# First three turned weights in slots of their own, later loads of W_fx and W_out, and the last tile's steps placed elsewhere among DVE's passes

## The chip, the cores and the metric

The kernel runs on one core of a Trainium2 chip. A core has five engines that run their own instruction lists and meet only at semaphores: PE (TensorE, matrix products into PSUM), DVE (VectorE), ACT (ScalarE), POOL (GpSimd) and SP (SyncE, which here issues DMAs). The metric is the device time of one execution in microseconds.

## The reference, cut to what matters

```
x = x + gnn(layernorm(x), edges)      # 3125 nodes, 256 features, 53125 edges
x = x + ffn(layernorm(x))

sage(x):  xp  = relu(x @ Wp + bp)
          out = mean over in-edges of xp[src] @ Wl + bl + x @ Wr
          return out / norm(out, per row)
gnn(x) = sage2(relu(sage1(x)))

ffn(x):   fx = x @ W_fx + b_fx;  xm = x @ W_x + b_x        # 8 heads of 64
          w  = softmax((xm @ W_slice + b_slice) / clip(temp), over 64 slices)
          token = (fx^T w) / (sum over nodes of w + 1e-5)     # 8 x 64 x 64
          o = softmax(q k^T * scale) v,  q, k, v = token @ W_q, W_k, W_v
          return (o spread back over the nodes by w) @ W_out + b_out
```

## The kernel before

The 3125 nodes are 25 tiles of 125 rows. The edges become a dense 3125 x 3125 matrix of counts in f16 (`adj`), so each layer's sum over edges is 25 products per tile on PE (`add_source`, L936). Stages, in order: tables and layer 1's projections, layer 1's sums with the building of `adj`, layer 2's sums, the slice stage, a short stage on the 64 tokens per head, and the outputs.

**Layer 2 and the slice stage overlap.** Tiles 0 to 15 (`FREED` = 16) are summed alone. From tile 16 on, PE does one sum of layer 2 (25 products) and one pass of the slice stage in turn. After tile 24 (`LAST`), passes 7 to 31 of the slice stage run alone. The four accumulators of layer 2's sums are the PSUM banks that the slices gather into, so no gathering begins until the last tile's sums are read out.

**One pass p of the slice stage**, engine by engine, each in program order:
- PE: `gather_slices(p - 7)` (`LAG` = 7; L1034, L1035 with the high halves of the weights, L1040 with the low ones), `logits(p)` (L1025, L1026), `turn_f(p + 1)` (L1015).
- DVE: `softmax(p)` (L1842 maximum, L1845 subtraction), `sums(p - 1)` (L1850 sum, L1851, L1852 reciprocal), `normed(p + 3)` (L1834).
- ACT: `f_turned(p)` (L1379, which PE's logits wait for), `weight_highs(p - 4)` (L1398), `row_highs(p + 2)` (L1389, waits for DVE's `normed`), `exps(p - 1)` (L1383).
- POOL: `quotient(p - 2)` (L782), `weight_lows(p - 4)` (L789), `row_lows(p + 2)` (L774).
- SP: a DMA transpose of one tile's weights, high and low halves together (L571), and the load of a tile of x1 that is needed later (`load_f`, L429).

The halves of the weights lie in a ring of `R` = 4 slots, `f_wp`. So `weight_highs(t)` waits until the transpose of tile t - 4 has landed (`wT_in`). The transposes write to `w_tr`, which lies over columns of `adj` that layer 2's sums still read. So SP waits for the end of these sums first:

```
            sp.wait_ge(agg_done[1], T)
            sp.dma_start(wfx, W_fx.rearrange("(k p) c -> p k c", p=P)).then_inc(mid_w_in, 16)
            sp.dma_start(wo, W_out.rearrange("(k p) c -> p k c", p=P)).then_inc(mid_w_in, 16)
            for t in range(T):
                sp.wait_ge(wl_ready, min(t + 1, LAST))
```

**The tail of layer 2** is mixed into DVE's list. `combine(1, ch, j, n)` (L1706) reads a tile's sums out of PSUM. ACT squares them (L1297) for the row norm. `finish(1, ch, 4)` normalises four tiles, adds the residual (L1729) and takes statistics (L1738). `moments` (L1793 to L1799, seven instructions on a few columns) turns statistics into variances, ACT's `stds` takes their roots (L1356, with a change of ACT's function table before and after), and `inverses` (L1803) inverts them. For tile 24, `finish(1, 6, 1)` is in pass 9, `moments(20, 25)` in pass 10, `stds` in ACT's pass 12, `inverses` in pass 14. The result is first needed by `normed(20)` in pass 17.

The order on each engine is written out by hand; nothing reorders it.

Of the kernel before, what the change touches and what calls it, by code (L numbers as in the profile page):

```python
# [14 lines left out]
P = 128  # L15
# [25 lines left out]
def bass_gnn_ffn_kernel(nc, x, src, dst, Wp1, bp1, Wl1, bl1, Wr1, Wp2, bp2, Wl2, bl2, Wr2,  # L41
# [58 lines left out]
    FREED = CT * (CH - 2)  # L100
    LAG, WEIGHT_LAG = 7, 4
    X_SLOTS, HALF_SLOTS, E_SLOTS = 3, LAG + 3, 3
# [18 lines left out]
    with ExitStack() as ctx:  # L121
# [53 lines left out]
        class Runs:  # L175
# [4 lines left out]

            def take(self, shape, dt=F32):
                n = 1
                for s in shape[1:]:
                    n *= s
                words = n if dt in (F32, I32) else (n + 1) // 2
                words = (words + 1) // 2 * 2
                run = next(run for run in self.rows if run[1] + words <= self.limit)
                part = Region(self.base[:, run[0] * self.width + run[1]:run[0] * self.width + self.limit], self.limit - run[1])
                run[1] += words
                return part.take(shape, dt)  # L190

# [108 lines left out]
        whole, late_rows = r.base, range(-(-r.at // row_words), T)  # L300
        r = Runs(whole, late_rows, row_words, 0, FREED // 2 * TN)
        f_wp = [r.take([P, 2, HG], F16) for _ in range(R)]
        f_wh, f_wl = [w[0:TN, 0, :] for w in f_wp], [w[0:TN, 1, :] for w in f_wp]
# [8 lines left out]
        bfx4 = r.take([P, HG])  # L312
        g_blocks = r.take([P, PAIRS, P])
        v_blocks = r.take([P, PAIRS, P])
        a_blocks = r.take([P, PAIRS, P])
        ident16 = r.take([P, P], F16)
# [21 lines left out]

        r = Runs(whole, late_rows, row_words, FREED // 2 * TN, row_words)
        y_in = [r.take([TN, C]) for _ in range(R)]  # L340
        y_o = [r.take([TN, C]) for _ in range(R)]
# [84 lines left out]
        def _(sp):  # L426
# [125 lines left out]
            sp.dma_start(wk, W_k).then_inc(qk_in, 16)  # L552
            sp.wait_ge(mid_clear, 8)
            for k in range(PAIRS):
# [8 lines left out]
            load_f(R + LAG - 1)  # L563
            sp.wait_ge(agg_done[1], T)
            sp.dma_start(wfx, W_fx.rearrange("(k p) c -> p k c", p=P)).then_inc(mid_w_in, 16)
            sp.dma_start(wo, W_out.rearrange("(k p) c -> p k c", p=P)).then_inc(mid_w_in, 16)
            for t in range(T):
                sp.wait_ge(wl_ready, min(t + 1, LAST))
                if t == LAST:
                    sp.wait_ge(mid_dve, BY_DVE["last_low"])  # L570
                sp.dma_start_transpose(w_tr[:, :, t * P:(t + 1) * P], f_wp[t % R].rearrange("p h c -> p (h c)")).then_inc(wT_in[t % R], 16)  # L571
                if t + R + LAG == EARLIER:
                    for j in range(CT):
                        sp.wait_ge(x1_stored[j], 16 * CH)
# [21 lines left out]
        def _(pool):  # L596
# [204 lines left out]
            for j in range(CT):  # L801
                store_x1(FREED - CT + j, j)
            for cleared in (bfx4, wv_two, g_two, g_blocks, v_blocks, a_blocks, bo, nr4):
                pool.memset(cleared, 0.0).then_inc(mid_clear, 1)
            pool.memset(f_first_row, 0.0).then_inc(mid_clear, 1)
            pool.wait_ge(mid_clear, 9)
            pool.memset(f_first_row[0:1, 0:G], 1.0).then_inc(mid_clear, 1)
# [6 lines left out]
            for p in range(CT, LAST + WEIGHT_LAG):  # L814
                slice_pass(p)
                if p == 2 * CT - 1:
                    for j in range(CT):
                        store_x1(EARLIER + j, j)
                if p == LAG + 4:
                    store_x1(LAST, 0)  # L820


        @block.tensor
        def _(pe):
# [310 lines left out]
            pe.wait_ge(mid_w_in, 16 * (PAIRS + 5))  # L1135
            pe.wait_ge(mid_clear, 10)

# [63 lines left out]
            def outputs(t, j):  # L1201
                if not isinstance(t, int) or t >= R:
                    pe.wait_ge(out_ready, t - R + 1)
                terms = [(a, b, k) for k in range(PAIRS) for a, b in ((0, 0), (0, 1), (1, 0))]
                for a, b, k in terms:
                    last = pe.matmul(ps[0:TN, j, 0:C], w_tr[:, a * PAIRS + k, bass.ds(P * t, TN)], t_half[:, b, k, :],  # L1206
                                     start=(a, b, k) == terms[0], stop=(a, b, k) == terms[-1])
                last.then_inc(out_done, 1)
# [13 lines left out]
        def _(act):  # L1222
# [177 lines left out]
            def slice_pass(p):  # L1400
                if p == 2 * CT:
                    squares(1, LAST, 0)
                if p < T:
                    f_turned(p)
                if p < 2 * CT:
                    squares(1, FREED + p, p % CT)
                if p == CT - 1:
                    norms(1, CH - 2, CT)
                if p == 2 * CT - 1:
                    norms(1, CH - 1, CT)  # L1410
                    stds(FREED - CT, EARLIER, 2)
                if WEIGHT_LAG <= p < T + WEIGHT_LAG:
                    weight_highs(p - WEIGHT_LAG)
                if p + 2 < T:
                    row_highs(p + 2)
                if 1 <= p <= T:
                    exps(p - 1)
                if p == LAG + 2:
                    norms(1, CH, 1)
                if p == LAG + 5:  # L1420
                    stds(EARLIER, T, 3)
# [19 lines left out]
            for half, name in enumerate(("low", "high")):  # L1441
                act.wait_ge(mid_pe, BY_PE[f"tok_{name}"])
                act.activation(tokT[TOP, 2 * half:2 * half + 2, :], ps[TOP, 2 + half, 0:2 * P].rearrange("p (k g) -> p k g", g=P)[:, :, 0:G],
                               ACT.Copy).then_inc(mid_act, 1)
            act.wait_ge(mid_clear, 8)
            top_blocks("gT", (4, 5), g_blocks)
# [30 lines left out]
        def _(dve):  # L1477
# [234 lines left out]

            def finish(k, ch, tiles):

                dve.wait_ge(nrm_ready[k], ch + 1)
                c.link(dve.tensor_scalar(nrm[:, 0:tiles], nrm[:, 0:tiles], EPS_NORM, None, ALU.max))
                c.link(dve.reciprocal(inv[:, 0:tiles], nrm[:, 0:tiles]))
# [6 lines left out]
                for j in range(tiles):  # L1724
                    if k == 0:
                        dve.tensor_scalar(o_t[:, j, :], o_t[:, j, :], inv[:, j:j + 1], 0.0, ALU.mult, ALU.max).then_inc(h_ready, 1)
                    else:
                        dve.wait_ge(res_loaded[j], LOADED * (ch + 1))
                        dve.scalar_tensor_tensor(out=o_t[:, j, :], in0=o_t[:, j, :], scalar=inv[:, j:j + 1], in1=x_res[:, j, :],  # L1729
                                                 op0=ALU.mult, op1=ALU.add).then_inc(x1_ready, 1)  # L1730
                        if j > 0:
                            row_stats(ch, j - 1)
                if k == 1:
                    row_stats(ch, tiles - 1)

# [129 lines left out]
            def slice_pass(p):  # L1865
# [9 lines left out]
                if p == LAG + 2:  # L1875
                    dve.wait_ge(mid_pe, BY_PE["g"])
                    dve.wait_ge(mid_clear, 8)
# [9 lines left out]
            for n in range(FREED, LAST):  # L1887
# [5 lines left out]
                if n == EARLIER + 1:  # L1893
                    moments(FREED - CT, EARLIER)
            finish(1, CH - 1, CT)
            combine(1, CH, 0, LAST)
            for p in range(LAG, T + 1):
                slice_pass(p)
                if p == LAG:
                    inverses(FREED - CT, EARLIER, 2)  # L1900
                if p == LAG + 2:
                    finish(1, CH, 1)
                if p == LAG + 3:
                    moments(EARLIER, T)
                if p == LAG + 7:
                    inverses(EARLIER, T, 3)
# [23 lines left out]
            for half, name in enumerate(("low", "high")):  # L1930
                dve.wait_ge(mid_pe, BY_PE[f"tok_{name}"])
                dve.tensor_copy(tokT[BOTTOM, 2 * half:2 * half + 2, :],
                                ps[BOTTOM, 2 + half, 0:2 * P].rearrange("p (k g) -> p k g", g=P)[:, :, G:2 * G]).then_inc(mid_dve, 1)
            bottom_blocks("gT", (4, 5), g_blocks)
            bottom_blocks("vT", (7, 0), v_blocks)
# [62 lines left out]
```

## Time and profile before

| | |
|---|---|
| median of 3 runs | 637.48 us (634.0 to 638.15) |
| the profiled execution | 637.89 us, of which the span shown by the trace is 636.1 us |
| PE busy in the span | 598.8 us (94%) |
| DVE, ACT, POOL busy | 375.8, 285.2, 144.4 us |
| mean granted clock of PE | 0.981 |
| chain of work that ended last | PE 85%, DVE 7% |

Times of rows are microseconds from the span's start. The chain of work is followed back from the last instruction, so time on it is time that the end depends on. A granted clock of 1.00 is PE's full 2.4 GHz; half of it is its lower level, 1.2 GHz.

### The profile page before, as it was taken

How to read it: one execution, taken by the hardware profiler on the slowest of the kernel's cores; microseconds unless marked ns; L12 is line 12 of the kernel's file. 1: busy time of each engine (PE TensorE's matmuls, PEld its weight loads, DVE VectorE, ACT ScalarE, POOL GpSimd, SP SyncE). 2: the span in 40 equal slices, each digit the busy share in tenths (PEclk: the TensorE clock that was granted, in tenths of full speed). 3: DMA queues.
4: the chain of work that ended last, by engine and by line, in shares of the span. 5: the costliest groups of instructions: out<-in, count | busy, mean ns of one | idle time of the engine just before them, and what ended most of it. 6: DMA issues, size and time to landing. Idle time of an engine off the chain costs nothing.

```text
span 636.1 us, 13282 instructions
## 1 busy us (share of the span) xinstructions
PE 598.8 (94%) x3806; PEld 445.6 (70%) x3806; DVE 375.8 (59%) x1038; ACT 285.2 (45%) x636; POOL 144.4 (23%) x202
## 2 busy tenths in 40 slices
PE   3988989899999999999999999999999986999898
PEld 2866868667777777777777766666666654777798
DVE  2848957777676576665742214333557868796432
ACT  2324656677676676666653201011244536663300
POOL 3184020000011011010111201101514446786000
PEclk9879998999999999999999999999999989999999
DMA  6232361300111110111111763113424095456165
GB/s 151 82 81 90 83 77 42 107 2 27 32 51 36 40 46 27 48 40 32 50 39 43 187 163 93 49 52 97 142 66 115 2 201 119 107 92 119 48 193 164
DMA packets 69767, 51.41 MB, mean 81 GB/s; under 512 B 35851, under 2 KB 66434, under 8 KB 69654
## 3 DMA queue, kind: packets, MB, share of 16 engines
q1 hardware_dynamic: 60699, 36.29, 23.1%
q0 software_dynamic: 5168, 11.31, 7.3%
q10 hardware_dynamic: 3850, 3.20, 1.6%
q8 instruction: 26, 0.43, 0.3%
q14 instruction: 24, 0.19, 0.1%
HBM read 27.63 MB, written 16.54 MB: 69 GB/s over the span
## 4 chain that ended last, share of the span: by engine, by line
PE 85%; DVE 7%; issue 2%; DMA 2%; SPq 2%; ACT 1%; DVEq 0%; ACTq 0%
PE ps L936 41%; PE ps L854 6%; PE ps L840 6%; PE ps L846 6%; PE ps L874 6%; PE ps L1206 5%; PE ps L1025 5%; DMA work<-in_x 2%; PE ps L1034 2%; PE ps L1035 2%; PE ps L1040 2%; PE ps L830 1%; SPq L429 1%; PE ps L1026 1%; PE ps L1015 1%
## 5 line engine op out<-in xcount | busy, mean ns | idle before, releaser
L936 PE MATMUL ps<-y,adj 125*125 125x512 f16 x1250 | 303.3, 379 | 1.7 <-ACT adj L1267 1.7
L936 PEld LDWEIGHTS ps<-y,adj 125*125 125x125 f16 (+1 forms) x1250 | 159.8, 136 | 75.4 <-ACT adj L1267 1.9
L1267 ACT ACTIVATE adj<-ps 128x500 f16<-128x500 f32 (+1 forms) x156 | 117.6, 758 | 58.6 <-PE ps L874 57.8
L1706 DVE SCALAR_TENSOR_TENSOR work<-ps,rcnt,work 125x256 f32<-125x256 f32 x100 | 48.2, 482 | 77.3 <-PE ps L936 55.1
L1537 DVE TENSOR_TENSOR work<-work,low_t 128x512 f16<-128x512 f16 x157 | 66.0, 421 | 23.9 <-PE ps L874 21.9
L874 PEld LDWEIGHTS ps<-work 128*128 128x128 f16 x628 | 49.4, 98 | 29.7 <-DVE work L1538 0.7
L729 POOL DMA_DIRECT2D y_scratch<-work x24 | 12.9, 537 | 248.0 <-DVE work L1505 248.0
L1538 DVE TENSOR_TENSOR work<-work,key_t 128x500 f16<-128x500 f16 x157 | 64.7, 412 | 0.0
L1297 ACT ACTIVATE ps<-work 125x256 f32<-125x256 f32 x50 | 20.3, 406 | 93.8 <-DVE work L1706 93.8
L874 PE MATMUL ps<-work 128*128 128x125 f16 x628 | 62.3, 221 | 0.1
L854 PE MATMUL ps<-wl,work 128*125 128x256 f32 x200 | 54.3, 395 | 6.1 <-DVE y L1505 5.6
L840 PEld LDWEIGHTS ps<-work,wp 128*128 128x128 f32 x400 | 55.3, 203 | 4.0 <-ACT work L1231 0.8
L840 PE MATMUL ps<-work,wp 128*128 128x125 f32 x400 | 56.5, 287 | 0.6 <-ACT work L1231 0.6
L846 PE MATMUL ps<-wr,work 128*125 128x256 f32 x200 | 53.7, 393 | 0.0
L1511 DVE TENSOR_TENSOR work<-ps,bias_l 125x256 f32<-125x256 f32 x50 | 20.8, 416 | 50.0 <-PE ps L846 43.6
L854 PEld LDWEIGHTS ps<-wl,work 128*125 128x125 f32 x200 | 35.5, 191 | 13.0 <-issue 6.8
L1025 PE MATMUL ps<-adj 128*125 128x512 f16 x150 | 37.5, 386 | 5.8 <-ACT adj L1379 5.7
L1238 ACT ACTIVATE work<-ps,bias_p 128x125 f32<-128x125 f32 x100 | 31.0, 362 | 25.0 <-PE ps L840 24.9
L846 PEld LDWEIGHTS ps<-wr,work 128*125 128x125 f32 x200 | 35.5, 198 | 3.3
L782 POOL TENSOR_TENSOR adj<-adj 125x512 f32<-125x512 f32 x24 | 26.4, 1102 | 41.8 <-DVE adj L1852 41.8
L1206 PE MATMUL ps<-y,adj 128*125 128x256 f16 x300 | 33.0, 273 | 1.1 <-DVE y L1950 1.1
L1206 PEld LDWEIGHTS ps<-y,adj 128*125 (+1 forms) x300 | 32.7, 137 | 1.5 <-DVE y L1950 1.5
(207 smaller groups left out, 690.5 us busy)
## 6 DMA issues: line engine op xcount, KB each, us to landing
work<-in_x SPq DMA_DIRECT2D x50, 112.0 KB
work<-xr_scratch SPq DMA_DIRECT2D x50, 112.0 KB
adj<-x_scratch SPq DMA_DIRECT2D x50, 112.0 KB
xr_scratch<-work POOLq DMA_DIRECT2D x25, 125.0 KB, 2.3
x_scratch<-work POOLq DMA_DIRECT2D x25, 125.0 KB, 2.2
y_scratch<-work POOLq DMA_DIRECT2D x24, 125.0 KB, 2.2
xr_scratch<-work SPq DMA_DIRECT2D x25, 112.0 KB
out<-adj ACTq DMA_DIRECT2D x25, 112.0 KB
```

The lines of the kernel that those rows point to most:

```text
L840: last = pe.matmul(ps[:, 5, mc * TN:(mc + 1) * TN], wp[:, kc, mc * P:(mc + 1) * P], hT[:, par, kc, :], start=(kc == 0), stop=(kc == 1))
L846: last = pe.matmul(ps[0:TN, 7, 0:C], hT[:, par, kc, :], wr[:, kc, :], start=(kc == 0), stop=(kc == 1))
L854: last = pe.matmul(ps[0:TN, 6, 0:C], xpT[:, par, kc, :], wl[:, kc, :], start=(kc == 0), stop=(kc == 1))
L874: last = pe.matmul(ps[:, bank, a * KEYS:(a + 1) * KEYS], oh_low[:, slot * 2 + a // 2, :, a % 2], oh_key[:, slot * 2 + a // 2, :, a % 2], s ...
L936: last = pe.matmul(ps[0:TN, j % AGG_BANKS[k], :], adj[0:TN, t, bass.ds(TN * n, TN)], y[0:TN, t, :], start=(t == 0), stop=(t == LAST))
L1025: pe.matmul(to, f_xT[t % 2][:, a, kc, :], wxs[b][:, kc, :], start=(kc + a + b == 0), stop=False)
L1206: last = pe.matmul(ps[0:TN, j, 0:C], w_tr[:, a * PAIRS + k, bass.ds(P * t, TN)], t_half[:, b, k, :], start=(a, b, k) == terms[0], stop=(a, ...
L1238: last = act.activation(xpT[:, par, mc, :], ps[:, 5, mc * TN:(mc + 1) * TN], ACT.Relu, bias=bias_p[:, mc:mc + 1])
L1267: act.activation(adj[:, :, bass.ds(g * SUB * D5, SUB * D5)].rearrange("p s (q d) -> p q s d", q=SUB), ps[:, BANK[q % GC], 0:SUB * KEYS].re ...
L1537: dve.tensor_tensor(oh_low[:, pairs], iota_low.unsqueeze(1).to_broadcast(to[0]), one[0], ALU.is_equal)
L1538: dve.tensor_tensor(oh_key[:, pairs], iota_key.unsqueeze(1).to_broadcast(to[1]), one[1], ALU.is_equal).then_inc(oh_ready, 1)
L1706: last = dve.scalar_tensor_tensor(out=o, in0=ps[0:TN, j % AGG_BANKS[k], half * C:(half + 1) * C], scalar=rcnt[0:TN, bass.ds(n, 1)], in1=o, ...
```

## The change

- `w_first`: three slots of their own for the turned weights of tiles 0, 1 and 2, in columns of `adj` that are free since tile 15. SP issues their transposes as soon as the halves are ready; the wait for the end of layer 2's sums now stands ahead of the fourth. The outputs read these three tiles from there.
- To make room, `g_blocks`, `v_blocks` and `a_blocks` move to columns that are free only after layer 2's sums. POOL clears them after its last pass instead of before its first. The counts of `mid_clear` that others wait for follow.
- SP issues the loads of W_fx and W_out ahead of the transpose of tile 14, no longer ahead of that of tile 0.
- DVE's `finish` of tiles 20 to 23 is cut in two: two tiles, then `combine` of tile 24, then the other two.
- The `moments` of tiles 20 to 24 move from pass 10 to 12, ACT's `stds` from 12 to 14, `inverses` from 14 to 16.

```
-    LAG, WEIGHT_LAG = 7, 4
+    LAG, WEIGHT_LAG, EARLY_TURNS = 7, 4, 3
...
+        w_first = [r.take([P, 2 * PAIRS, P], F16, 8) for _ in range(EARLY_TURNS)]
...
+        def turned_weights(t, tokens):
+            if isinstance(t, int) and t < EARLY_TURNS:
+                return w_first[t][:, :, 0:tokens]
+            return w_tr[:, :, bass.ds(P * t, tokens)]
...
-            sp.wait_ge(agg_done[1], T)
-            sp.dma_start(wfx, W_fx.rearrange("(k p) c -> p k c", p=P)).then_inc(mid_w_in, 16)
-            sp.dma_start(wo, W_out.rearrange("(k p) c -> p k c", p=P)).then_inc(mid_w_in, 16)
             for t in range(T):
+                if t == EARLY_TURNS:
+                    sp.wait_ge(agg_done[1], T)
+                if t == 2 * LAG:
+                    sp.dma_start(wfx, W_fx.rearrange("(k p) c -> p k c", p=P)).then_inc(mid_w_in, 16)
+                    sp.dma_start(wo, W_out.rearrange("(k p) c -> p k c", p=P)).then_inc(mid_w_in, 16)
                 sp.wait_ge(wl_ready, min(t + 1, LAST))
...
-            finish(1, CH - 1, CT)
+            finish(1, CH - 1, CT, range(0, 2))
             combine(1, CH, 0, LAST)
+            finish(1, CH - 1, CT, range(2, CT))
...
-                if p == LAG + 3:
+                if p == LAG + 5:
                     moments(EARLIER, T)
```

SP, before: the load of tile 10 of x1, then the two weight loads behind the wait for layer 2's sums, then the first transpose.

```order
L429 DMA adj<-x1_scratch 112x256 [waits f_xn_ready]
L429 DMA adj<-x1_scratch 13x256
L565 DMA y<-in_W_fx 128x2x512 [waits agg_done1]
L566 DMA y<-in_W_out 128x4x256
L571 DMA_TRANSPOSE adj<-adj 128x8x128 [waits wl_ready]
```

SP, after: the same load, three transposes with their loads (one is shown), the fourth with the wait; further on, the last load of x1 and the two weight loads.

```order
L439 DMA adj<-x1_scratch 112x256 [waits f_xn_ready]
L439 DMA adj<-x1_scratch 13x256
L583 DMA_TRANSPOSE adj<-adj 128x8x128 [waits wl_ready]
...
L583 DMA_TRANSPOSE adj<-adj 128x8x128 [waits wl_ready,agg_done1]
...
L439 DMA adj<-x1_scratch 112x256 [waits f_xn_ready,x1_stored0]
...
L578 DMA y<-in_W_fx 128x2x512
L579 DMA y<-in_W_out 128x4x256
L583 DMA_TRANSPOSE adj<-adj 128x8x128 [waits wl_ready] x10
```

The wait for layer 2's sums has moved behind three transposes, and the two weight loads behind fourteen.

DVE, before, at the end of layer 2: `finish` of tiles 20 to 23 (L1729, L1738), `combine` of tile 24 (L1706), and the start of pass 7 (L1842).

```order
L1717 RECIPROCAL work<-work 125x4
L1729 SCALAR_TENSOR_TENSOR work<-work 125x256 x2
L1738 BN_STATS stats<-work 125x6
...
L1738 BN_STATS stats<-work 125x6 x2
L1706 SCALAR_TENSOR_TENSOR work<-ps,rcnt,work 125x256 x2
L1842 TENSOR_REDUCE adj<-ps 125x8
```

DVE, after, at the same place (L1745 and L1754 are `finish`, L1720 is `combine`, L1858 the start of pass 7).

```order
L1732 RECIPROCAL work<-work 125x4
L1745 SCALAR_TENSOR_TENSOR work<-work 125x256 x2
L1754 BN_STATS stats<-work 125x6 x2
L1720 SCALAR_TENSOR_TENSOR work<-ps,rcnt,work 125x256 x2
L1745 SCALAR_TENSOR_TENSOR work<-work 125x256 x2
L1754 BN_STATS stats<-work 125x6 x2
L1858 TENSOR_REDUCE adj<-ps 125x8
```

`combine` of tile 24 now stands ahead of two of the four residual sums and two of the four statistics.

## Rows read from the trace of the kernel before

**Rows 1.** Windows: us, busy of PE, PEld, DVE, ACT, POOL, PEclk, DMA share, GB/s.

```profile
512.70:516.30 3.60, 3.60 (x20) 2.55 (x18) 1.65 (x6) 0.00 (x0) 1.11 (x1) 0.53 1.12 284
...
539.20:543.50 4.30, 4.30 (x20) 2.80 (x21) 1.86 (x3) 3.78 (x6) 2.34 (x3) 0.61 0.72 151
```

**Rows 2.** Timeline of PE: start, us, instruction, idle before it and its releaser.

```profile
509.78 0.39 PE L1015 MATMUL ps<-adj 125*128 125x125 f16 x4
512.25 0.28 PE L1034 MATMUL ps<-adj 125*128 125x257 f16 x1 [2.09 <-ACT ps L1297]
...
521.11 1.51 PE L1025 MATMUL ps<-adj 128*125 128x512 f16 x6 [0.98 <-ACT adj L1379]
...
539.19 1.95 PE L1025 MATMUL ps<-adj 128*125 128x512 f16 x6 [4.29 <-ACT adj L1379]
...
543.96 1.46 PE L1025 MATMUL ps<-adj 128*125 128x512 f16 x6
...
548.76 0.27 PE L1034 MATMUL ps<-adj 125*128 125x257 f16 x1
...
550.08 1.46 PE L1025 MATMUL ps<-adj 128*125 128x512 f16 x6
...
591.92 0.46 PE L1170 MATMUL ps<-adj 128*128 128x128 f32 x2 [0.26 <-DVE adj L1932]
```

**Rows 3.** Timeline of DVE at the end of layer 2.

```profile
508.57 0.42 DVE L1738 BATCH_NORM_STATS2 stats<-work 125x6 f32<-125x256 f32 x1
...
510.68 0.98 DVE L1706 SCALAR_TENSOR_TENSOR work<-ps,rcnt,work 125x256 f32<-125x256 f32 x2
```

**Rows 4.** Timeline of ACT.

```profile
511.69 0.39 ACT L1297 ACTIVATE ps<-work 125x256 f32<-125x256 f32 x1 [3.26 <-DVE work L1706]
...
519.13 0.63 ACT L1398 ACTIVATE adj<-adj 125x512 f16<-125x512 f32 x1 [6.46 <-DMA adj<-adj]
...
537.16 1.28 ACT L1356 ACT_TABLE_LOAD   x1
...
568.67 0.62 ACT L1398 ACTIVATE adj<-adj 125x512 f16<-125x512 f32 x1
570.49 0.42 ACT L1389 ACTIVATE adj<-adj 125x257 f16<-125x257 f32 x1 [1.20 <-DVE adj L1834]
```

**Rows 5.** Timeline of DVE in passes 8 to 11.

```profile
518.35 0.69 DVE L1842 TENSOR_REDUCE adj<-ps 125x8 f32<-125x512 f32 x1 [3.93 <-PE ps L1026]
...
522.88 0.69 DVE L1842 TENSOR_REDUCE adj<-ps 125x8 f32<-125x512 f32 x1 [0.50 <-PE ps L1026]
...
527.39 0.69 DVE L1842 TENSOR_REDUCE adj<-ps 125x8 f32<-125x512 f32 x1
...
530.05 1.01 DVE L1793 TENSOR_TENSOR work<-stats 125x5 f32<-125x5 f32 x1
...
532.95 0.17 DVE L1797 TENSOR_TENSOR work<-work 125x5 f32<-125x5 f32 x1
...
533.43 0.68 DVE L1842 TENSOR_REDUCE adj<-ps 125x8 f32<-125x512 f32 x1
```

**Rows 6.** Timeline of POOL: clearing, the first low halves, pass 11, the last low halves.

```profile
455.95 2.63 POOL L804 MEMSET adj<- 128x512 f32 x8
...
489.65 1.09 POOL L789 TENSOR_TENSOR adj<-adj 125x512 f16<-125x512 f32 x1
...
529.92 1.11 POOL L782 TENSOR_TENSOR adj<-adj 125x512 f32<-125x512 f32 x1 [1.44 <-DVE adj L1852]
...
580.31 3.77 POOL L789 TENSOR_TENSOR adj<-adj 125x512 f16<-125x512 f32 x3
```

**Rows 7.** Timeline of SP's issues.

```profile
488.83 0.91 SPq L429 DMA_DIRECT2D adj<-x_scratch  x2
508.46 0.40 SPq L565 DMA_DIRECT2D y<-in_W_fx  x1
...
559.06 0.96 SPq L429 DMA_DIRECT2D adj<-x_scratch  x2
```

More of the change, by code:

```diff
@@ L179, in __init__, with take @@
                 self.base, self.width, self.start, self.limit, self.rows = base, width, start, limit, [[s, start] for s in rows]
-            def take(self, shape, dt=F32):
+            def take(self, shape, dt=F32, align=1):
                 n = 1
@@ L186, in take @@
                 words = (words + 1) // 2 * 2
[L187 to L190, printed above, removed]
+                for run in self.rows:
+                    at = run[0] * self.width + run[1]
+                    at += -at % align
+                    end = run[0] * self.width + self.limit
+                    if at + words <= end:
+                        run[1] = at + words - run[0] * self.width
+                        return Region(self.base[:, at:end], end - at).take(shape, dt)
+                assert False, (words, self.rows)
         def over_work():
@@ L312, in bass_gnn_ffn_kernel @@
         bfx4 = r.take([P, HG])
-        g_blocks = r.take([P, PAIRS, P])
-        v_blocks = r.take([P, PAIRS, P])
-        a_blocks = r.take([P, PAIRS, P])
         ident16 = r.take([P, P], F16)
@@ L339, in bass_gnn_ffn_kernel @@
         r = Runs(whole, late_rows, row_words, FREED // 2 * TN, row_words)
+        g_blocks = r.take([P, PAIRS, P])
+        v_blocks = r.take([P, PAIRS, P])
+        a_blocks = r.take([P, PAIRS, P])
         y_in = [r.take([TN, C]) for _ in range(R)]
@@ L552, in _ @@
             sp.dma_start(wk, W_k).then_inc(qk_in, 16)
-            sp.wait_ge(mid_clear, 8)
+            sp.wait_ge(mid_clear, 3)
             for k in range(PAIRS):
@@ L570, in _ @@
                     sp.wait_ge(mid_dve, BY_DVE["last_low"])
-                sp.dma_start_transpose(w_tr[:, :, t * P:(t + 1) * P], f_wp[t % R].rearrange("p h c -> p (h c)")).then_inc(wT_in[t % R], 16)
+                sp.dma_start_transpose(turned_weights(t, P), f_wp[t % R].rearrange("p h c -> p (h c)")).then_inc(wT_in[t % R], 16)
                 if t + R + LAG == EARLIER:
@@ L802, in _ @@
                 store_x1(FREED - CT + j, j)
-            for cleared in (bfx4, wv_two, g_two, g_blocks, v_blocks, a_blocks, bo, nr4):
+            for cleared in (bfx4, wv_two, bo, g_two, nr4):
                 pool.memset(cleared, 0.0).then_inc(mid_clear, 1)
             pool.memset(f_first_row, 0.0).then_inc(mid_clear, 1)
-            pool.wait_ge(mid_clear, 9)
+            pool.wait_ge(mid_clear, 6)
             pool.memset(f_first_row[0:1, 0:G], 1.0).then_inc(mid_clear, 1)
@@ L820, in _ @@
                     store_x1(LAST, 0)
+            for cleared in (g_blocks, v_blocks, a_blocks):
+                pool.memset(cleared, 0.0).then_inc(mid_clear, 1)
         @block.tensor
@@ L1135, in _ @@
             pe.wait_ge(mid_w_in, 16 * (PAIRS + 5))
-            pe.wait_ge(mid_clear, 10)
+            pe.wait_ge(mid_clear, 7)
             def turn_s(k, banks):
@@ L1205, in outputs @@
                 for a, b, k in terms:
-                    last = pe.matmul(ps[0:TN, j, 0:C], w_tr[:, a * PAIRS + k, bass.ds(P * t, TN)], t_half[:, b, k, :],
+                    last = pe.matmul(ps[0:TN, j, 0:C], turned_weights(t, TN)[:, a * PAIRS + k, :], t_half[:, b, k, :],
                                      start=(a, b, k) == terms[0], stop=(a, b, k) == terms[-1])
@@ L1419, in slice_pass @@
                     norms(1, CH, 1)
-                if p == LAG + 5:
+                if p == LAG + 7:
                     stds(EARLIER, T, 3)
@@ L1444, in _ @@
                                ACT.Copy).then_inc(mid_act, 1)
-            act.wait_ge(mid_clear, 8)
+            act.wait_ge(mid_clear, 10)
             top_blocks("gT", (4, 5), g_blocks)
@@ L1711, in combine, with finish @@
                 last.then_inc(o_ready[k], 1)
[L1713 to L1717, printed above, removed]
+            def finish(k, ch, tiles, part=None):
+                if part is None or part.start == 0:
+                    dve.wait_ge(nrm_ready[k], ch + 1)
+                    c.link(dve.tensor_scalar(nrm[:, 0:tiles], nrm[:, 0:tiles], EPS_NORM, None, ALU.max))
+                    c.link(dve.reciprocal(inv[:, 0:tiles], nrm[:, 0:tiles]))
+                part = part or range(tiles)
                 if k == 1 and tiles == 1:
@@ L1723, in finish @@
                     return
-                for j in range(tiles):
+                for j in part:
                     if k == 0:
@@ L1730, in finish @@
                                                  op0=ALU.mult, op1=ALU.add).then_inc(x1_ready, 1)
-                        if j > 0:
+                        if j > part.start:
                             row_stats(ch, j - 1)
                 if k == 1:
-                    row_stats(ch, tiles - 1)
+                    row_stats(ch, part.stop - 1)
             def row_stats(ch, j):
@@ L1876, in slice_pass @@
                     dve.wait_ge(mid_pe, BY_PE["g"])
-                    dve.wait_ge(mid_clear, 8)
+                    dve.wait_ge(mid_clear, 5)
                     for part in (TOP, BOTTOM):
@@ L1902, in _ @@
                     finish(1, CH, 1)
-                if p == LAG + 3:
+                if p == LAG + 5:
                     moments(EARLIER, T)
-                if p == LAG + 7:
+                if p == LAG + 9:
                     inverses(EARLIER, T, 3)
@@ L1933, in _ @@
                                 ps[BOTTOM, 2 + half, 0:2 * P].rearrange("p (k g) -> p k g", g=P)[:, :, G:2 * G]).then_inc(mid_dve, 1)
+            dve.wait_ge(mid_clear, 10)
             bottom_blocks("gT", (4, 5), g_blocks)
```

## The prediction

> **What bounds the kernel now.** I read the chain of work first. It is PE nearly everywhere; only two stretches of the second half leave it, both where layer 2 ends and the slice stage goes on alone. Then the timeline of PE from 505 to 552 us, for its holes. There are three that matter [rows 2]. PE ends pass 7 with the turns that start at 509.78 and resumes at 512.25, 2.09 us idle, released by ACT's square of tile 24. It waits 0.98 us at 521.11 and 4.29 us at 539.19, both times for ACT's copy of the turned tile. Two of the holes cost again afterwards, because the granted clock falls: it is 0.53 from 512.70 to 516.30 and 0.61 from 539.20 to 543.50 [rows 1], so that PE works at its lower level for much of these 3.6 and 4.3 us. After the hole of 0.98 us no such fall shows. With the waits and the clock taken together, some 11 us are at stake; after 544 us PE is full until the gathers end.
>
> Then, for each hole, the engine named as releaser. Hole one: ACT squares at 511.69, having waited 3.26 us for DVE's `combine` [rows 4], which stood at 510.68 behind all of `finish` [rows 3]. Hole two: ACT's `weight_highs(4)` waited 6.46 us for the transpose of tile 0 and began at 519.13 [rows 4], while the two weight loads ahead of it on SP's queue were issued at 508.46 [rows 7]. ACT is in order, so everything behind it was late. Hole three has another cause. From 522.88 to 533.43 DVE does not stop [rows 5]: pass 9 with tile 24's `finish`, then pass 10, then `moments`, which take 533.43 - 530.05 = 3.38 us. PE's logits of pass 13 start at 539.19, that is 9.14 us after `moments` began: 3.38 us, one DVE pass, ACT's two copies and exponentials, and a table load for `stds` (1.28 us at 537.16 [rows 4]).
>
> **The change part by part.**
>
> *`combine` of tile 24 earlier.* After the two residual sums DVE is at 508.57 [rows 3]; two statistics of at most 0.42 us each bring `combine` to about 509.3 instead of 510.68. Layer 2's sums are finished by then (SP saw them by 508.46 [rows 7]). From `combine` to PE's restart the trace has 512.25 - 510.68 = 1.57 us, so PE restarts at 510.85, 1.4 us earlier, after a hole of about 0.85 us. The nearest row to that is 0.98 us without a fall of the clock, the other is 2.09 us with one; I take none. The 3.6 us at 0.53 then give back 3.6 x 0.47 = 1.7 us (bounds 0 and 1.7). The rest of `finish` follows `combine`, so DVE begins pass 7 when it did before, and its logits are waiting already.
>
> *Three transposes early.* SP is through its loads of layer 2 by 488.83 + 0.91 us [rows 7] and the first low halves are ready at 489.65 + 1.09 us [rows 6], so tile 0's transpose goes out near 490.8 and nothing is queued behind it that anyone lacks. `weight_highs(4)` finds it landed; the 6.46 us vanish, and with them the 0.98 us of hole two. Behind the new wait, ahead of the fourth transpose, stands the load of tile 14 of x1, which `normed` uses only in pass 11.
>
> *Where DVE then stands.* The gap from PE's logits to DVE's pass is 522.88 - 521.11 = 1.77 us. A gather is 550.08 - 548.76 = 1.32 us, a whole pass (550.08 - 543.96) / 2 = 3.06 us, so logits and turns are 1.74 us [rows 2, 5]. From 510.85 PE does three gathers and one pair of logits and turns, 5.7 us, and two small turns that I put at 0.2 us: logits of pass 9 at 516.7, DVE's pass 9 at 518.5 instead of 522.88. That is 4.4 us won, and all of the gain that I find.
>
> *`moments` two passes later.* Before, DVE was not behind when `moments` began: pass 11's logits were about ready. Moving them takes nothing off DVE and gives it no idle time to hide them in; a plain DVE pass is 530.05 - 527.39 = 2.66 us against PE's 3.06 us, but with POOL's interference and the way through ACT the slack per pass is some tenths. Pass 9 with its extras is 527.39 - 522.88 = 4.51 us. So after the change `moments` begin at the earliest at 518.5 + 4.51 + 3 x 2.66 = 531.0; I add 0.4 us for short waits for PE, 531.4. As `stds` moved by two passes too, the same 9.14 us follow, and PE's logits of pass 15 start at 540.5. PE itself would have been there at 516.7 + 6 x 3.06 = 535.1. **So hole three comes back at pass 15**, with about 4.3 us in one piece and 1.1 us of shorter waits before it. The clock falls again as it did at 4.29 us: from 539.19 to 543.96 the pass took 4.77 us. Logits of pass 16 then start at 540.5 + 4.8 = 545.3; before, at 550.08. **The gain there is 4.8 us**, and the passes that follow are the same in both kernels.
>
> *What the seven instructions of `moments` cost.* The first lasts 1.01 us and ends with POOL's quotient, which ran from 529.92 for 1.11 us; a like one without POOL lasts 0.17 us [rows 5, 6]. Alone, the seven would take about 1.3 us, 2.0 us less. After the change POOL's quotient starts at the same point of a pass, so I keep 3.38 us and hold 1.3 for the range. The Trainium skill, SBUF — State Buffer, section "Who interferes with whom", says that a VectorE instruction with two inputs in SBUF and a GpSimd one that reads SBUF shut each other out, and that whoever issues first keeps the port for its whole instruction. The trace agrees here (1.01 us against 0.17 us); by that rule the moved instructions pay 3.38 us or 1.3 us according to which engine is ahead in pass 12.
>
> *W_fx and W_out.* They are issued after the load that stands at 559.06 + 0.96 us [rows 7] and ahead of tile 14's transpose, which `weight_highs(18)` needs at 568.67. Behind that, ACT waits for DVE until 570.49 in any case, so a landing up to 569.87 (570.49 less its 0.62 us) costs nothing [rows 4]. In the trace, loads and first transpose together took from 508.46 to 519.13, 10.67 us, with the stores of four tiles in flight beside them; here that would end at 570.7, 0.8 us too late. Without those stores I take 0, bounds 0 and 0.8 us. The Trainium skill, DMA: Bandwidth & Descriptors, section "Bandwidth", has 6.15 us for 1 MB into SBUF; an estimate from that page would end the loads at 566.2 and cost nothing. No row shows these loads alone.
>
> *Clears.* Eight clears took 2.63 us [rows 6], so three are 1.0 us. At the start POOL waited for ACT behind them, so nothing is won. At the end they follow POOL's last low halves (580.31 + 3.77 us), and the blocks are first written after PE's products of 591.92 [rows 2]: 6.8 us of cover. Reading the first three tiles' weights from other slots changes no instruction of the outputs. Both: 0.
>
> **Sum.** Of the profiled execution's 637.89 us, 4.8 us go: 633.1. That execution lies 0.4 us above the median of the runs, so I predict 632.7 us.
>
> **The rivals.**
>
> *The moved `moments` cost less.* If POOL is not ahead of them in pass 12, they take 1.3 us and hole three is 2.3 us; if the clock then stays up, another 1.7 us (4.77 against 3.06) are kept. That is 4.8 + 2.0 = 6.8 to 8.5 us: 630.7 to 629.0. For it: DVE and POOL shift against each other in the new place. Against: in rows 5 and 6 POOL starts on the reciprocal that DVE has just made, and that order stays. 0.20.
>
> *The spread does what its name says* and pass 12 finds DVE idle: hole three and its clock both go, 4.8 + 4.3 + 1.7 = 10.8 us, 626.7. Against: DVE has no 3.4 us to spare before pass 17. 0.04.
>
> *The clock falls at the restart all the same.* 1.7 us are not won: 634.4. For it: 0.85 us is an idle stretch right ahead of it. 0.12.
>
> *The change does not do what it says:* DVE, not the transposes, paced passes 8 and 9, and all comes out as before, 637.5. Against: DVE waited 3.93 us for PE at 518.35 [rows 5]. 0.08.
>
> *Slower: the weight loads hold up the transposes.* They share SP's queue with the transposes of tiles 14 to 17. From a landing 4.8 us past 569.87 on, 14.6 us after the issue, the gain is gone; if the 10.67 us doubled, tile 14 would land at 581.4, 11.5 us late, and the time would be 644. Against: half of that was seen even beside the stores. 0.04.
>
> **How the numbers follow.** The forecast keeps 0.52. A change of under 1% (6.4 us) is about what a measurement of this kernel can tell from none. Faster by more needs under 631.1: the first two rivals, and a little of the forecast's own spread, 0.27. Slower by over 1% is the last rival, 0.04. The rest, 0.69, is within 1%. The range goes from the first rival's better end, 628.8, to 637.2, which takes in the restart's clock, 0.8 us for the loads and most of the no-change case.
>
> **What would show it.** Right: PE's hole after pass 7 under 1 us with the granted clock at 1.00 behind it; no wait of ACT for a transpose near 519; DVE's pass 9 near 518.5; no hole over 1 us ahead of pass 13, but one of about 4.3 us ahead of the logits of pass 15, with `moments` taking over 3 us; no late `weight_highs(18)`. Wrong: no hole at pass 15, or a wait for a transpose after the weight loads.

## The result and the profile after

The changed kernel takes 633.03 us (median of 20 runs, 630.19 to 635.23), the kernel before 636.3 us beside it (20 runs, 633.32 to 638.15). The ratio is 0.9952, 95% interval 0.9937 to 0.9967: about 3.1 us less (2.1 to 4.0), within 1%. The profiled execution took 633.19 us with a span of 631.3 us and a mean granted clock of 0.984; that of before 637.89, 636.1 and 0.981.

The spans differ by 4.8 us, just the forecast, but not all of that is the change's. POOL's timelines, first before and then after, already stand 1.23 us apart near 204 us, ahead of every instruction that the diff touches:

```profile
204.84 0.53 POOL L729 DMA_DIRECT2D y_scratch<-work  x1 [8.94 <-DVE work L1505]
```

```profile
203.61 0.53 POOL L741 DMA_DIRECT2D y_scratch<-work  x1 [8.94 <-DVE work L1519]
```

DVE's pass 6 begins 1.22 us earlier in the new profile, so the fewer clears and the first transposes, which lie in between, won and lost nothing up to there. I therefore measure a **stage time**: from the start of pass 6 on DVE to DVE's first instruction after the last gathers. The next two lines are DVE's timeline before, the fence behind them the same after.

```profile
502.84 0.69 DVE L1842 TENSOR_REDUCE adj<-ps 125x8 f32<-125x512 f32 x1 [0.51 <-PE ps L1026]
...
586.13 0.16 DVE L1911 TENSOR_SCALAR adj<-ps 128x4 f32<-128x4 f32 x1 [1.50 <-PE ps L1040]
```

```profile
501.62 0.69 DVE L1858 TENSOR_REDUCE adj<-ps 125x8 f32<-125x512 f32 x1 [0.51 <-PE ps L1040]
...
507.95 0.98 DVE L1720 SCALAR_TENSOR_TENSOR work<-ps,rcnt,work 125x256 f32<-125x256 f32 x2
...
517.28 0.69 DVE L1858 TENSOR_REDUCE adj<-ps 125x8 f32<-125x512 f32 x1 [0.39 <-PE ps L1040]
...
530.75 1.01 DVE L1809 TENSOR_TENSOR work<-stats 125x5 f32<-125x5 f32 x1
...
534.13 0.68 DVE L1858 TENSOR_REDUCE adj<-ps 125x8 f32<-125x512 f32 x1
...
581.39 0.16 DVE L1928 TENSOR_SCALAR adj<-ps 128x4 f32<-128x4 f32 x1 [1.48 <-PE ps L1054]
```

The stage took 83.29 us before and takes 79.77 us now: 3.52 us won. The other 1.22 us were there ahead of it; at the kernel's start the same stretch shows PE's clock lower in the profile of before. The two fences are windows of before and of after (columns as in [rows 1]).

```profile
30.00:40.00 10.00, 10.00 (x42) 7.48 (x41) 2.97 (x12) 1.94 (x6) 7.31 (x7) 0.58 0.19 45
```

```profile
30.00:40.00 10.00, 10.00 (x52) 7.63 (x52) 3.61 (x13) 2.33 (x7) 7.29 (x6) 0.67 0.21 53
...
509.50:518.00 8.50, 8.47 (x67) 6.43 (x68) 7.06 (x18) 4.36 (x9) 5.38 (x7) 1.00 0.51 128
...
539.85:545.50 5.65, 5.62 (x23) 3.59 (x24) 2.23 (x5) 3.82 (x6) 2.46 (x3) 0.53 0.57 116
```

The lower two stand behind the first and the third hole. PE's timeline after shows the holes, which answer to [rows 2]:

```profile
509.53 0.28 PE L1048 MATMUL ps<-adj 125*128 125x257 f16 x1 [0.58 <-ACT ps L1311]
...
519.72 1.51 PE L1039 MATMUL ps<-adj 128*125 128x512 f16 x6 [0.57 <-ACT adj L1393]
...
539.88 2.82 PE L1039 MATMUL ps<-adj 128*125 128x512 f16 x6 [4.28 <-ACT adj L1393]
...
545.54 1.46 PE L1039 MATMUL ps<-adj 128*125 128x512 f16 x6
```

Hole one shrank from 2.09 to 0.58 us, and the clock behind it is 1.00 instead of 0.53. The 0.98 us of hole two, at pass 9, are gone; the 0.57 us at 519.72 stand at pass 10, where the kernel before waited 0.46 us. Hole three is back at pass 15 with 4.28 us and the clock behind it is 0.53; that pass takes 545.54 - 539.88 = 5.66 us. The timelines of ACT, POOL and SP after, in one order of time, answer to [rows 4], [rows 6] and [rows 7]:

```profile
489.60 1.37 SPq L583 DMA_TRANSPOSE adj<-adj  x1
...
511.11 0.63 ACT L1412 ACTIVATE adj<-adj 125x512 f16<-125x512 f32 x1 [1.16 <-issue]
...
530.62 1.11 POOL L794 TENSOR_TENSOR adj<-adj 125x512 f32<-125x512 f32 x1 [0.35 <-DVE adj L1868]
...
537.85 1.28 ACT L1370 ACT_TABLE_LOAD   x1
...
555.37 0.41 SPq L578 DMA_DIRECT2D y<-in_W_fx  x1
...
563.87 0.62 ACT L1412 ACTIVATE adj<-adj 125x512 f16<-125x512 f32 x1
...
579.29 1.45 POOL L834 MEMSET adj<- 128x512 f32 x3
```

`weight_highs` finds its transpose landed at 511.11 (tile 4) and, after the weight loads, at 563.87 (tile 18): neither waits for a DMA. The first transpose goes out at 489.60, and no transpose of this trace took more than 5.3 us from issue to landing. POOL's clears now end at 579.29 + 1.45 = 580.74, ahead of the stage's end.

### The profile page after: what moved, and what is told of

The parts are those of the page before. It is cut to its first block and busy times, and to the rows that moved or that the text cites. A ratio compares the mean times of both kernels' runs of the same rounds, so it can differ in the third digit from the quotient of the medians.

```text
span 631.3 us, 13284 instructions
## 1 busy us (share of the span) xinstructions
PE 597.1 (95%) x3806; PEld 444.9 (70%) x3806; DVE 374.8 (59%) x1038; ACT 285.6 (45%) x636; POOL 144.6 (23%) x202
## 5 line engine op out<-in xcount | busy, mean ns | idle before, releaser
L1720 DVE SCALAR_TENSOR_TENSOR work<-ps,rcnt,work 125x256 f32<-125x256 f32 x100 | 48.2, 482 | 76.4 <-PE ps L950 42.8
L741 POOL DMA_DIRECT2D y_scratch<-work x24 | 12.9, 537 | 247.9 <-DVE work L1519 247.9
L868 PE MATMUL ps<-wl,work 128*125 128x256 f32 x200 | 56.1, 405 | 5.4 <-DVE y L1519 4.9
L860 PE MATMUL ps<-wr,work 128*125 128x256 f32 x200 | 52.3, 385 | 0.0
L860 PEld LDWEIGHTS ps<-wr,work 128*125 128x125 f32 x200 | 34.2, 191 | 3.0
L794 POOL TENSOR_TENSOR adj<-adj 125x512 f32<-125x512 f32 x24 | 26.4, 1100 | 42.3 <-DVE adj L1868 42.3
```

Of the source, the lines that this page charges most:

```text
L860: last = pe.matmul(ps[0:TN, 7, 0:C], hT[:, par, kc, :], wr[:, kc, :], start=(kc == 0), stop=(kc == 1))
L868: last = pe.matmul(ps[0:TN, 6, 0:C], xpT[:, par, kc, :], wl[:, kc, :], start=(kc == 0), stop=(kc == 1))
L1720: last = dve.scalar_tensor_tensor(out=o, in0=ps[0:TN, j % AGG_BANKS[k], half * C:(half + 1) * C], scalar=rcnt[0:TN, bass.ds(n, 1)], in1=o, ...
```

## The experiments

My theory: the earlier `combine` and a free SP queue win the front of the stage; hole three is set by DVE's `moments` with POOL beside them and by `stds`' table load, wherever they stand; how much the clock takes behind it is a matter of the execution. Rivals: the early transposes are what wins; the place of `moments` matters; the weight loads' new place matters.

All results in one table. "Pass" is PE's pass behind hole three, from logits to logits; "rest" is the stage time without it, which takes the varying clock behind that hole out. Many of the intervals overlap, so small differences are read from the stages. Each experiment has 4 to 12 runs but one traced execution, so stage, holes and pass are single values. "Holes" are those at PE's restart, the longer of those at passes 9 and 10 (pass 9 in before and e_both_back, pass 10 in the others), and hole three. Four stages came out up to 0.8 us below the range expected (e_weights_front, e_combine_back, e_moments_back, e_no_stds); in the first three the pass of 4.51 to 4.71 us against after's 5.66 us accounts for it.

| kernel | median, before beside it (us) | ratio, 95% interval | stage | holes | pass | rest |
|---|---|---|---|---|---|---|
| before | | 1 | 83.29 | 2.09, 0.98, 4.29 | 4.77 | 78.52 |
| after | 633.03, 636.3 | 0.9952 [0.9937, 0.9967] | 79.77 | 0.58, 0.57, 4.28 | 5.66 | 74.11 |
| e_turns_back | 634.1, 637.58 | 0.9951 [0.993, 0.9973] | 80.13 | 0.56, 0.57, 4.28 | 6.04 | 74.09 |
| e_weights_front | 633.88, 637.08 | 0.9952 [0.9927, 0.9977] | 78.76 | 0.59, 0.57, 4.28 | 4.56 | 74.20 |
| e_both_back | 636.97, 637.77 | 0.9977 [0.9947, 1.0007] | 83.87 | 0.59, 3.10, 4.27 | 4.78 | 79.09 |
| e_combine_back | 635.15, 637.58 | 0.997 [0.9945, 0.9994] | 81.81 | 2.03, 0.57, 4.27 | 4.51 | 77.30 |
| e_moments_back | 632.98, 637.58 | 0.9935 [0.9914, 0.9956] | 78.95 | 0.51, 0.57, 4.28 | 4.71 | 74.24 |
| e_spread | 631.69, 637.08 | 0.992 [0.9887, 0.9954] | 78.33 | 0.48, 0.57, 2.57 | 4.80 | 73.53 |
| e_no_stds | 629.11, 637.08 | 0.9879 [0.9837, 0.9922] | 75.81 | 0.59, 0.57, 2.76 | 3.11 | 72.70 |
| e_aggr | 628.64, 637.58 | 0.9865 [0.9834, 0.9896] | 74.52 | 0.58, 0.56, 1.44 | 3.25 | 71.27 |
| e_aggr_alone | 632.45, 637.77 | 0.9905 [0.9872, 0.9938] | 78.44 | 2.02, 0.46, 1.49 | 3.25 | 75.19 |
| e_best | 630.35, 637.77 | 0.9869 [0.9832, 0.9906] | 75.17 | 0.59, 0.48, 1.59 | 3.11 | 72.06 |

**e_turns_back**: the wait for layer 2's sums ahead of all transposes again, the weight loads still late.

```
-                if t == EARLY_TURNS:
+                if t == 0:
                     sp.wait_ge(agg_done[1], T)
```

> The changed kernel, with the wait for the end of layer 2's sums ahead of the first transpose again; the weight loads stay behind tile 13's. The yardstick of all these runs is the slice stage: from the start of DVE's pass 6 to DVE's first instruction after the gathers, 83.3 us before, 79.8 us after the change. Theory: hole two came from the loads of W_fx and W_out ahead of the first transpose, which are gone here, so tile 0's transpose lands about 3 to 5 us after 508 and the stage stays at 79.8 to 80.5 us. Rival: the early issue itself is what frees ACT; then weight_highs(4) waits some us again, PE waits about 1 us, and the stage is 81 us or more.

ACT now waits for the transposes, as its timeline shows:

```profile
513.27 0.63 ACT L1412 ACTIVATE adj<-adj 125x512 f16<-125x512 f32 x1 [2.13 <-DMA adj<-adj]
...
517.27 0.63 ACT L1412 ACTIVATE adj<-adj 125x512 f16<-125x512 f32 x1 [1.39 <-DMA adj<-adj]
```

Nobody waits for ACT then: the rest is 74.09 against 74.11 us. The early transposes by themselves win nothing once no load stands ahead of them.

**e_weights_front**: the weight loads right behind the wait at the fourth transpose.

```
                 if t == EARLY_TURNS:
                     sp.wait_ge(agg_done[1], T)
-                if t == 2 * LAG:
                     sp.dma_start(wfx, ...)
...
```

> The changed kernel, with the loads of W_fx and W_out back at the end of layer 2's sums, now ahead of the fourth transpose. Theory: tile 3's transpose lands near 518, and weight_highs(7) needs it only near 522; the stage stays at 79.5 to 80.3 us. Rival: the loads at this place cost PE about 1 us as before; 81 us.

The ratio is that of after. In stage time PE's logits of pass 15 come at 38.26 us, as in after, and the rests differ by 0.09 us. What differs is the clock behind a hole of the same length; the timeline and the window of PE:

```profile
539.93 2.82 PE L1038 MATMUL ps<-adj 128*125 128x512 f16 x6 [4.28 <-ACT adj L1392]
```

```profile
539.90:544.50 4.60, 4.57 (x24) 3.00 (x25) 1.32 (x3) 3.82 (x6) 2.46 (x3) 0.67 0.68 142
```

**e_both_back**: both edits of SP's queue undone, so that wait and loads stand ahead of the first transpose as they did before, with `combine` early.

```
-                if t == EARLY_TURNS:
+                if t == 0:
                     sp.wait_ge(agg_done[1], T)
-                if t == 2 * LAG:
                     sp.dma_start(wfx, ...)
...
```

> The changed kernel, with both of SP's edits undone: the weight loads stand ahead of the first transpose again, and all of it behind the end of layer 2's sums. The earlier combine and the later moments stay. Theory: each of SP's two edits alone was enough, and without either the transpose of tile 0 lands near 519 again while PE now arrives at the logits of pass 9 some 4 us earlier than before the change; so hole two grows to about 4 us, the clock falls behind it, and the earlier combine is eaten up: 82.5 to 85 us for the stage. Rival: hole two is 1 us as before the change; 80.5 to 81 us.

The wait of before is back, at 6.90 us on ACT, and the hole is larger than before, 3.10 us against 0.98. In stage time (pass 6 starts at 502.05 here) PE was ready for pass 9 at 519.26 - 3.10 - 502.05 = 14.11 us, against 521.11 - 0.98 - 502.84 = 17.29 us before. That is 3.2 us sooner, while ACT, released by the transpose, began only 1.1 us sooner (15.23 against 16.29 us). The clock falls behind this hole. ACT's and PE's timelines and the window:

```profile
517.28 0.63 ACT L1411 ACTIVATE adj<-adj 125x512 f16<-125x512 f32 x1 [6.90 <-DMA adj<-adj]
...
519.26 2.82 PE L1038 MATMUL ps<-adj 128*125 128x512 f16 x6 [3.10 <-ACT adj L1392]
```

```profile
519.20:523.00 3.80, 3.74 (x13) 2.10 (x15) 1.66 (x6) 2.98 (x7) 3.38 (x4) 0.50 0.74 161
```

Its rest of 79.09 us is no better than before's 78.52. So without an edit of the queue the early `combine` is eaten up, and either edit alone is enough.

**e_combine_back**: `finish` of tiles 20 to 23 in one piece, ahead of `combine`.

```
-            finish(1, CH - 1, CT, range(0, 2))
+            finish(1, CH - 1, CT)
             combine(1, CH, 0, LAST)
-            finish(1, CH - 1, CT, range(2, CT))
```

> The changed kernel, with tile 24's combine behind all of finish again. Theory: PE's hole after pass 7 is 2.1 us again, the clock falls behind it (about 0.53 for 3.6 us), DVE's pass 9 starts some 3 us later, and the stage is 82 to 83 us: the earlier combine is most of the gain. Rival: the transposes are most of the gain; then the stage stays within 1 us of 79.8 us.

```profile
509.74 0.28 PE L1048 MATMUL ps<-adj 125*128 125x257 f16 x1 [2.03 <-ACT ps L1311]
```

```profile
509.70:513.30 3.60, 3.56 (x20) 2.65 (x21) 2.10 (x7) 1.86 (x4) 1.72 (x2) 0.61 0.33 101
```

PE's timeline and window: the hole at the restart is back, and so is the low clock behind it. The rest grows by 77.30 - 74.11 = 3.19 us, close to the 1.4 + 1.7 us that the prediction gave this edit.

**e_moments_back**: `moments`, `stds` and `inverses` where they were before.

```
-                if p == LAG + 5:
+                if p == LAG + 3:
                     moments(EARLIER, T)
...
```

> The changed kernel, with moments, stds and inverses at passes 10, 12 and 14 again. Theory: the place is worth nothing; the hole of 4.3 us stands ahead of the logits of pass 13 instead of 15, the stage is 79.3 to 80.3 us. Rival: moments right behind tile 24's finish cost more than two passes later; 81 us or more.

```profile
531.67 2.82 PE L1039 MATMUL ps<-adj 128*125 128x512 f16 x6 [4.28 <-ACT adj L1393]
```

The same 4.28 us of PE's timeline, at pass 13 instead of 15, and a rest within 0.13 us. The place of `moments` is worth nothing.

**e_spread**: the seven instructions over four passes.

```
-                if p == LAG + 5:
-                    moments(EARLIER, T)
+                if p in (LAG + 3, LAG + 4, LAG + 5, LAG + 6):
+                    k = p - LAG - 3
+                    moments(EARLIER, T, range(k, k + 1) if k < 3 else range(3, 7))
...
```

> The changed kernel, with the seven instructions of moments dealt out over passes 10 to 13 (one, one, one, four). Theory: DVE has only some tenths of idle time in a pass, so most of the 3.4 us still reach PE, but as holes of about 1 us each, after which the clock stays up: the stage is 76 to 78 us. Rival: the total is what counts and the clock falls all the same; 79 to 80 us.

A miss: the stage is above what I expected. DVE's timeline shows why, with one of POOL's quotients (L794) ahead:

```profile
526.78 1.11 POOL L794 TENSOR_TENSOR adj<-adj 125x512 f32<-125x512 f32 x1 [1.41 <-DVE adj L1871]
...
526.91 1.01 DVE L1810 TENSOR_TENSOR work<-stats 125x5 f32<-125x5 f32 x1
...
530.61 1.00 DVE L1811 TENSOR_TENSOR work<-stats 125x5 f32<-125x5 f32 x1
...
534.31 1.01 DVE L1812 TENSOR_TENSOR work<-stats 125x5 f32<-125x5 f32 x1
...
538.02 1.01 DVE L1813 TENSOR_SCALAR work<-work 125x5 f32<-125x5 f32 x1
...
540.88 0.68 DVE L1861 TENSOR_REDUCE adj<-ps 125x8 f32<-125x512 f32 x1
```

In each pass the part begins 0.12 to 0.13 us after one of POOL's quotients (the first at 526.78), and its first instruction ends with it. The four parts take 1.01 + 1.00 + 1.01 + (540.88 - 538.02 = 2.86) = 5.9 us of DVE where together they took 3.38. The hole is only spread too: 0.44 and 0.43 us at passes 13 and 14, then 2.57, and behind the last one the clock fell (pass of 4.80 us), which I had not expected.

**e_no_stds**: `stds` of tiles 20 to 24 left out, and `inverses` invert the variance; the square root of these five tiles is not computed.

```
-                if p == LAG + 7:
-                    stds(EARLIER, T, 3)
...
```

> The changed kernel, with moments as they are, but without the square root of the variances of tiles 20 to 24: stds is left out for them, with its two table loads, and inverses takes the variance itself. Theory: moments hold DVE for 3.4 us and are the larger part of the hole; it falls by the 1.4 us of load and root to about 2.9 us, and the stage is 76 to 78.5 us, by whether the clock falls. Rival: the table loads cause the hole; then it is under 1 us.

```profile
537.70 1.51 PE L1039 MATMUL ps<-adj 128*125 128x512 f16 x6 [2.76 <-ACT adj L1393]
```

```profile
537.50:541.50 4.00, 3.80 (x27) 2.81 (x28) 3.42 (x8) 2.60 (x6) 4.00 (x5) 1.00 0.52 119
```

On PE the hole loses 4.28 - 2.76 = 1.52 us, near the 1.41 us from the table load to the copy for PE in after (537.85 to 539.26), and the clock stays at 1.00.

**e_aggr**: five aggregating instructions (one per tile, from the six statistics to mean and variance) in place of the seven small ones. ACT's root takes the variances from there and adds the epsilon, and `normed` takes the means.

```
+                if t0 == EARLIER:
+                    for t in range(t0, t1):
+                        last = dve.bn_aggr(mv2[:, t - t0, :], stats2[0:TN, t, :])
+                    last.then_inc(var2_ready, 1)
+                    return
...
```

> The changed kernel, with the seven instructions of moments for tiles 20 to 24 replaced by five instructions that aggregate one tile's statistics each (one input, about 0.2 us); ACT adds the epsilon in its root. Both table loads of stds stay. Theory: moments caused the hole of 4.3 us, because DVE loses 3.4 us to them; with about 1.0 us instead the hole falls to 1 to 2 us, the clock stays up, and the stage is 74.5 to 77 us. Rival: ACT's two table loads cause the hole; then it stays above 3 us and the stage above 78.5 us.

POOL, DVE, ACT and PE of this kernel:

```profile
531.94 1.11 POOL L795 TENSOR_TENSOR adj<-adj 125x512 f32<-125x512 f32 x1 [0.35 <-DVE adj L1878]
532.07 0.44 DVE L1813 BATCH_NORM_AGGREGATE work<-stats 125x2 f32<-125x6 f32 x5
...
536.23 1.28 ACT L1372 ACT_TABLE_LOAD   x1
537.53 0.30 ACT L1372 ACTIVATE work<-work 125x5 f32<-125x5 f32 x1
537.73 0.57 ACT L1397 ACTIVATE adj<-ps 128x500 f16<-128x500 f16 x1
...
538.35 1.51 PE L1040 MATMUL ps<-adj 128*125 128x512 f16 x6 [1.44 <-ACT adj L1397]
...
539.14 1.28 ACT L1401 ACT_TABLE_LOAD   x1
540.44 0.63 ACT L1401 ACTIVATE adj<-adj 125x512 f32<-125x512 f32 x1
```

All five take 0.44 us in the place that cost 3.38 us, though POOL's quotient began 0.13 us ahead of them here too. Hole three is 1.44 us, the clock stays up (pass of 3.25 us), and the stage is 79.77 - 74.52 = 5.25 us shorter than after: 2.84 from the hole, 2.41 from the pass behind it. The Trainium skill, SBUF — State Buffer, section "Who interferes with whom", says that a VectorE instruction with two inputs in SBUF contends with a GpSimd instruction that reads SBUF. That fits these rows: the small instructions of e_spread pay for POOL's quotient, and an aggregation, with one input, does not. No run takes POOL away from the seven, so that POOL is what makes them slow is read from these rows, not shown by an edit. The section also lists `tensor_scalar` among the instructions that can take the shared ports in a mode of two ports, when its operands allow it; e_spread's instruction of that kind (538.02, one input, 1.01 us) agrees.

**e_aggr_alone**: the same edit on the kernel before.

```
+                if t0 == EARLIER:
+                    for t in range(t0, t1):
+                        last = dve.bn_aggr(mv2[:, t - t0, :], stats2[0:TN, t, :])
...
```

> The kernel before, with the five aggregating instructions in place of the seven of moments for tiles 20 to 24, and nothing else. Theory: hole three falls from 4.3 to 1 to 2 us and its clock stays up, as it did in the changed kernel: 83.3 us less some 5 us, 77.5 to 79 us, which is more than the whole change gained. Rival: without the change's other edits DVE is late anyway and the gain is under 2 us.

```profile
511.70 0.28 PE L1035 MATMUL ps<-adj 125*128 125x257 f16 x1 [2.02 <-ACT ps L1298]
...
520.00 1.51 PE L1026 MATMUL ps<-adj 128*125 128x512 f16 x6 [0.43 <-ACT adj L1383]
...
535.27 1.51 PE L1026 MATMUL ps<-adj 128*125 128x512 f16 x6 [1.49 <-ACT adj L1383]
```

PE's holes: the first as before, the third 1.49 us. Against before the stage is 83.29 - 78.44 = 4.85 us shorter, where the whole change wins 3.52; 4.77 - 3.25 = 1.52 us of it lie in the pass behind the hole. Some 0.55 us are not the edit's: hole two is 0.43 us here against 0.98, and ACT's wait for the first transpose 5.89 us against 6.46, though nothing ahead of them was touched. The same queue was that much faster in this execution. The two ratios just touch (0.9938 and 0.9937), so the order of the two medians is likely, not settled.

**e_best**: e_aggr, with ACT's `norms` of tile 24 and `stds` moved ahead of `row_highs` in their passes.

```
+                if p == LAG + 7:
+                    stds(EARLIER, T, 3)
                 if p + 2 < T:
                     row_highs(p + 2)
...
```

> The changed kernel with the aggregating instructions, and with ACT's norms of tile 24 and stds moved ahead of row_highs in their passes, so that the first of the two table loads falls into ACT's wait for DVE. Theory: the holes of 0.57 us (pass 10) and 1.44 us (pass 15) shrink by most of one load's 1.28 us each where ACT waits 1.2 us: the stage is 72.8 to 74.2 us, against 74.5 us with the aggregating instructions alone. Rival: the second load, ahead of the exponentials, sets the hole; 74.5 us.

Another miss, on ACT and PE:

```profile
533.75 1.28 ACT L1372 ACT_TABLE_LOAD   x1
...
535.68 1.28 ACT L1401 ACT_TABLE_LOAD   x1
...
537.51 0.57 ACT L1397 ACTIVATE adj<-ps 128x500 f16<-128x500 f16 x1
...
538.13 1.51 PE L1040 MATMUL ps<-adj 128*125 128x512 f16 x6 [1.59 <-ACT adj L1397]
```

Both table loads now fall ahead of the copy that PE waits for (537.51); in e_aggr the second came after it. The hole grew from 1.44 to 1.59 us instead of closing, and a hole of 0.60 us is new at pass 12. Its ratio is e_aggr's, so e_aggr, which is the simpler edit, stands as the version that beats both kernels.

## Why the prediction came out as it did

The forecast of 632.7 us lies 0.3 us from the median, and that closeness is luck: it takes 4.8 us off the 637.5 us of three runs, while the kernel before took 636.3 us beside the change and the gain was 3.1 us. Its steps, held against the runs (times of after plus 1.22 us stand on the prediction's scale):

- **`combine` earlier**: restart forecast at 510.85 after a hole of 0.85 us, the clock at 1.00 (by its own rows the hole would be 510.85 - (512.25 - 2.09) = 0.69 us). Measured 509.53 + 1.22 = 510.75, 0.58 us and 1.00. That the clock would fall all the same did not happen.
- **DVE's pass 9** at 518.5: measured 517.28 + 1.22 = 518.50.
- **The three early transposes** were named as what removes hole two. This attribution was wrong in part: they are enough (e_weights_front, with the loads in front again), but they are not needed (e_turns_back), and only e_both_back brings the hole back. Either edit of the queue does it. The term itself was right in size. The load of tile 14 of x1 stands behind the fourth transpose, not ahead of it as the prediction has it; the order of issues changes nothing in the sum.
- **Hole three comes back** at pass 15: yes, 4.28 us. `moments` began at 530.75 + 1.22 = 531.97 instead of 531.4, as the passes ahead of them took 530.75 - 517.28 = 13.47 us where 12.9 us were allowed, and took 534.13 - 530.75 = 3.38 us, as kept; POOL was ahead of them, at 530.62. The rival that they come cheaper, and the one in which the spread does what its name says, fall with that and with e_moments_back.
- **The pass behind hole three** was taken from one row as 4.77 us and took 5.66. This is the mis-sized term: 0.9 us, and 0.6 us for the later `moments`, put logits of pass 16 in after at 545.54 + 1.22 = 546.8 instead of 545.3. The four other kernels with a hole of 4.27 or 4.28 us at this place and `moments` in one piece in pass 12 show 4.51 to 6.04 us, so one execution's value was no constant. The 20 executions of the changed kernel had mean granted clocks of 0.980 to 0.989 and spans of 628.4 to 633.5 us, so the clock does differ from one execution to the next; what makes it differ stays open.
- **The weight loads** at 0: `weight_highs(18)` does not wait, and e_weights_front changes nothing. From the issue of the loads to its start there were 563.87 - 555.37 = 8.50 us, less than the 10.67 us of the row that the upper bound came from. The slower rival did not occur. The clears, put at 1.0 us, took 1.45, and end before DVE's first instruction after the gathers, so nothing waits for them.

So the gain is 3.5 us of the stage where 4.8 were forecast; by the ratio 3.1. The span's total agreed with the forecast only because 1.22 us came from the execution's start. Of the rest of 4.41 us (78.52 - 74.11), the table gives 3.2 to `combine` given a free queue, and 1.2 (78.52 - 77.30) to the queue without it; without the queue `combine` wins nothing. The second figure is the less certain one, as hole two alone was 0.98 and 0.43 us in two executions with the same queue. The lower end of the range, 628.8, is named as the first rival's better end, which the prediction puts at 629.0; the result lies far from both.

## What to carry to other kernels

A step that is moved keeps its cost when it meets the same neighbour in its new place, and a step cut in pieces may meet that neighbour once for each piece. Remove the cost (another instruction, e_aggr) before moving it. And when two edits open the same path, undo each alone and both together: one may do nothing except where the other is missing.

## What the runs showed of the hardware that was not expected

- Five aggregations took 0.44 us in the place where seven small instructions took 3.38 us.
- The clock fell behind idle stretches of 2.02 and 2.03 us at the restart but not behind 2.76 us in e_no_stds, and it fell again behind 2.57 us in e_spread; e_aggr_alone's window after its 2.02 us:

```profile
512.10:515.70 3.60, 3.60 (x21) 2.58 (x20) 1.70 (x6) 0.02 (x1) 1.11 (x1) 0.55 1.04 311
```

  Length alone did not decide it; what did is not settled here. Behind equal holes of 4.27 to 4.29 us the pass took 4.51 to 6.04 us, against 3.06 us at full clock.
- The Trainium skill, ScalarE: Activation LUTs, section "What ACT_TABLE_LOAD costs", has 1.28 us for a load and 1.38 us more for a drain. The load agrees (1.28 us in every row), the drain does not show: in e_aggr the next instruction began 537.53 - 536.23 = 1.30 us after the load's start, and 540.44 - 539.14 = 1.30 us after the second one's. Nor does it show ahead of the load, which began 0.02 us after the instruction before it had ended (536.21).
